# A four-layer transformer kernel on one core: the layer norm at the start of the first two layers done in halves of four tiles, the keys' weights loaded and rounded first

**Profiler page.** How to read it: one execution, slowest core, us unless ns; L and a number is a source line. 1 busy time by engine, 2 the same in 40 slices (tenths; PEclk the granted TensorE clock), 3 DMA queues, 4 the chain that set the end, 5 groups by cost and what they waited for, 6 DMA issues and landing times.

```text
span 2059.5 us, 31304 instructions
## 1 busy us (share of the span) xinstructions
PE 1879.4 (91%) x9714; PEld 1241.4 (60%) x9714; DVE 1383.7 (67%) x3813; ACT 965.7 (47%) x2004; POOL 1232.9 (60%) x1600
## 2 busy tenths in 40 slices
PE   4899999999995899999999989998889999888985
PEld 3555556656594566666666567887556665445554
DVE  7787778777443676666667556456678888776733
ACT  2435444454454555555554534555344544444443
POOL 1668976767735267677678710011357777788743
PEclk9999999999997899999999989999899999999998
DMA  5335222131162434434434220000322322222233
GB/s 145 88 93 146 56 71 50 44 83 39 31 195 67 99 73 112 98 78 108 98 83 103 64 85 21 1 12 4 89 54 56 73 62 63 72 64 75 55 108 102
DMA packets 125966, 155.54 MB, mean 76 GB/s; under 512 B 21880, under 2 KB 66200, under 8 KB 125544
## 3 DMA queue, kind: packets, MB, share of 16 engines
q1 hardware_dynamic: 121704, 145.42, 28.5%
q0 software_dynamic: 4096, 8.12, 1.2%
HBM read 47.84 MB, written 17.40 MB: 32 GB/s over the span
## 4 chain that ended last, share of the span: by engine, by line
PE 60%; POOL 12%; DVE 12%; issue 10%; ACT 4%; DMA 1%; POOLq 0%; SPq 0%; DVEq 0%; ACTq 0%
PE P L841 59%; POOL acc L1604 5%; POOL yd L1621 3%; DVE P L1995 2%; POOL xg L1612 2%; POOL pr L1582 2%; POOL acc L1601 1%; ACT pr L1363 1%; DVE mx L1984 1%; DVE mx L2005 1%; PE P L926 1%; DMA xg<-xs,sidx 1%; DVE qB L1956 1%; PE P L868 1%; DVE bst L1895 0%
## 5 line engine op out<-in xcount | busy, mean ns | idle before, releaser
L1604 POOL TENSOR_TENSOR acc<-acc,pr 128x512 f32<-128x512 f32 (+3 forms) x768 | 678.1, 906 | 61.5 <-ACT pr L1363 37.1
L1363 ACT ACTIVATE pr<-P 128x512 f32<-128x512 f32 (+1 forms) x768 | 396.2, 567 | 312.2 <-PE P L841 306.6
L841 PE MATMUL P<-pr,vt 128*64 128x512 f32 (+3 forms) x2304 | 433.4, 501 | 17.9 <-POOL pr L1582 17.8
L841 PE MATMUL P<-qA,kA 128*128 128x512 f32 (+2 forms) x1024 | 395.7, 390 | 28.6 <-ACT pr L1363 23.1
L1582 POOL TENSOR_SCALAR_AFFINE_SELECT pr<-pr 128x256 f32<-128x256 f32 x384 | 157.9, 411 | 360.4 <-ACT pr L1363 257.0
L841 PE MATMUL P<-qB,kB 128*128 128x512 f32 (+2 forms) x1024 | 367.9, 365 | 0.0
L841 PE MATMUL P<-kA,qA 128*128 128x512 f32 (+2 forms) x1152 | 312.1, 373 | 18.0 <-DVE rd L2043 4.3
L841 PEld LDWEIGHTS P<-qA,kA 128*128 128x128 f32 x1024 | 194.4, 190 | 154.1 <-issue 73.4
L1984 DVE TENSOR_REDUCE mx<-P 128x1 f32<-128x512 f32 x384 | 244.7, 684 | 53.5 <-PE P L841 51.8
L841 PEld LDWEIGHTS P<-pr,vt 128*64 128x64 f32 x2304 | 142.4, 138 | 222.6 <-issue 150.2
L841 PEld LDWEIGHTS P<-kA,qA 128*128 128x128 f32 x1152 | 193.5, 195 | 124.3 <-issue 67.1
(11 more groups left out here) (348 smaller groups left out, 2695.7 us busy)
## 6 DMA issues: line engine op xcount, KB each, us to landing
qA<-hq SPq DMA_DIRECT2D x384, 128.0 KB
kA<-stage SPq DMA_DIRECT2D x158, 128.0 KB
qB<-qB SPq DMA_DIRECT2D x96, 128.0 KB, 2.4
kB<-stage SPq DMA_DIRECT2D x79, 128.0 KB, 2.4
nr<-null_share SPq DMA_DIRECT2D x64, 128.0 KB
yd<-in_c_zero SPq DMA_DIRECT2D x32, 128.0 KB, 2.8
w<-in_L_W SPq DMA_DIRECT2D x16, 256.0 KB, 6.0
xg<-xg SPq DMA_DIRECT2D x24, 129.0 KB
```

Of the source, the lines that this page charges most:

```text
L841: return P.matmul(out, lhs, rhs, start=start, stop=stop)
L1363: S.activation(a.pr[slot][:, r, 512 - wide:512], m.bank[b][:, 512 - wide:512], AF.Exp, scale=0.125).then_inc(s.free[b], 1)
L1604: G.tensor_tensor(acc[:, sl], acc[:, sl], pt[:, sl], ALU.add).then_inc(s.acc, 1)
```

**Old kernel.**

| what | value |
|---|---|
| executions | 2050.78, 2054.17, 2054.45 us, median 2054.17 us |
| the profiled execution | 2061.33 us, span 2059.5 us |
| PE busy | 1879.4 us, 91% of the span |
| DVE busy | 1383.7 us, 67% |
| POOL busy | 1232.9 us, 60% |
| ACT busy | 965.7 us, 47% |
| chain that ended last | PE 60%, POOL 12%, DVE 12%, issue 10%, ACT 4%, DMA 1% |
| granted TensorE clock | 0.961 of full speed |

**Task.**

```python
xn = _layernorm(x)
s = attention(xn)
g = silu(ffn(xn))
x = x + s * g
```

**Modification.** The norm of half 0 is worked in two parts of four tiles (`norm_items`), in layers 0 and 1. In layer 0 the two pieces of the keys' weights are loaded and rounded first, and the first key block (`k`, `radd`, `khi`, `klo`) of rows 0 to 511 is placed behind two query pieces and around the second transpose. The queries' second halves (pieces 5 and 6) are rounded after `q`, `k` and `v` of rows 512 to 1023 have been issued, and the DVE part of `const` after those of rows 0 to 511. The identity has a semaphore and a place of its own among the loads; groups 2 and 3 of `x` are loaded last. In layer 1 group 0 passes through `comb`, `sil` and `xup` before group 1, and `k` and `q` of rows 0 to 511 are placed ahead of the second transpose.

```diff
-PIECES = {0: (("Wq", 0, 512, "wq"), ("Wq", 512, 512, "wq"), ("Wq_rot", 0, 512, "rq"), ("Wq_rot", 512, 512, "rq"),
-              ("Wk", 0, 256, "wk"), ("Wk_rot", 0, 256, "rk"), ("Wv", 0, 256, "wv")),
+PIECES = {0: (("Wk", 0, 256, "wk"), ("Wk_rot", 0, 256, "rk"), ("Wq", 0, 512, "wq"), ("Wq_rot", 0, 512, "rq"),
+              ("Wv", 0, 256, "wv"), ("Wq", 512, 512, "wq"), ("Wq_rot", 512, 512, "rq")),
...
-def norm_order(L, h):
-    return [("ln1", L, h), ("lnr", L, h), ("ln2", L, h)] + [("xT", L, g) for g in (2 * h, 2 * h + 1)]
+def norm_tiles(kind, *k):
+
+    if kind == "aln1":
+        return 8 * k[0], 8 * k[0] + 8
+    L, h, *c = k
+    return (8 * h + 4 * c[0], 8 * h + 4 * c[0] + 4) if c else (8 * h, 8 * h + 8)
+
+
+def norm_items(L, h, c):
+    return [(kind, L, h, c) for kind in ("ln1", "lnr", "ln2")]
...
 def whole_order():
     od = Order()
-    od.extend([("xld", 0), ("xld", 1), ("const",)] + [("wld", 0, i) for i in range(4)] + [("xld", 2), ("xld", 3)])
-    od.extend([("wld", 0, i) for i in range(4, 7)] + [("ald", 0), ("rtld", 0)])
-    od.extend(norm_order(0, 0))
-    od.extend([("wsp", 0, i) for i in range(len(PIECES[0]))])
-    attention_order(od, 0, behind_first(), late_norm(0))
+    od.extend([("xld", 0), ("idld",), ("xld", 1)] + [("wld", 0, i) for i in range(4)] + [("ald", 0)])
+    od.extend([("wld", 0, i) for i in range(4, 7)] + [("cld",), ("xld", 2), ("xld", 3), ("rtld", 0)])
+    od.extend(norm_items(0, 0, 0) + [("ln1", 0, 0, 1), ("wsp", 0, 0), ("wsp", 0, 1), ("xT", 0, 0), ("lnr", 0, 0, 1), ("ln2", 0, 0, 1)])
+    od.extend([("wsp", 0, 2), ("wsp", 0, 3), ("k", 0, 0, 0, 0), ("radd", 0, "k", 0, 0, 0), ("xT", 0, 1), ("khi", 0, 0, 0, 0),
+               ("klo", 0, 0, 0, 0), ("wsp", 0, 4)])
+    attention_order(od, 0, behind_first(), late_norm(0), [[("const",)], [], [("wsp", 0, 5)], [("wsp", 0, 6)]])
...
-    od.extend(update_order(0, (0, 1)) + norm_order(1, 0))
+    od.extend(update_order(0, (0,)) + [("comb", 0, 1)] + norm_items(1, 0, 0)[:1] + [("sil", 0, 1), ("xup", 0, 1)])
+    od.extend(norm_items(1, 0, 0)[1:] + [("ln1", 1, 0, 1), ("xT", 1, 0)] + norm_items(1, 0, 1)[1:])
+    od.extend([("k", 1, 0, 0, 0), ("khi", 1, 0, 0, 0), ("klo", 1, 0, 0, 0), ("q", 1, 0, 0, 0), ("xT", 1, 1)])
...
             if kind == "xT":
                 L, g = k
-                w.wait_ge(s.const, 1)
-                w.wait_ge(s.xn_v, 4 * od.nth("ln2", L, g // 2))
-                w.wait_ge(s.xn_a, 4 * od.nth("ln2", L, g // 2))
+                w.wait_ge(s.id_in, 16)
+                w.wait_ge(s.xn_v, pl.normed[L, g])
+                w.wait_ge(s.xn_a, pl.normed[L, g])
...
             elif kind == "close":
+                w.wait_ge(s.const, 1)
...
             elif kind in ("ln1", "aln1"):
-                lo, h = 8 * k[-1], 8 * k[-1] + 8
+                lo, h = norm_tiles(*item)
                 if kind == "ln1":
                     if k[0] == 0:
-                        w.wait_ge(s.x_in[2 * k[1]], 16)
-                        w.wait_ge(s.x_in[2 * k[1] + 1], 16)
+                        for g in range(lo // 4, h // 4):
+                            w.wait_ge(s.x_in[g], 16)
                     else:
-                        w.wait_ge(s.xup, od.nth("xup", k[0] - 1, 2 * k[1] + 1))
+                        w.wait_ge(s.xup, od.nth("xup", k[0] - 1, h // 4 - 1))
```

More of the change, by code:

```diff
@@ L715, in signals @@
     s.pool, s.kqz, s.radd, s.sel, s.acc, s.ab0, s.resid = one("pool_step"), one("kqz"), one("radd"), one("sel"), one("acc"), one("ab0"), one("resid")
-    s.x_in, s.const_in, s.rt_in, s.a_in, s.w_raw = some("x_in", 4), one("const_in"), one("rt_in"), one("a_in"), some("w_raw", 7)
+    s.id_in, s.x_in, s.const_in, s.rt_in, s.a_in, s.w_raw = one("id_in"), some("x_in", 4), one("const_in"), one("rt_in"), one("a_in"), some("w_raw", 7)
     s.zx, s.zy = {0: one("zx0"), 3: one("zx3")}, {0: one("zy0"), 3: one("zy3")}
@@ L746, in __init__ @@
                     used[slot] += 1
+        self.normed, n = {}, 0
+        for it in od.items:
+            if it[0] == "ln2":
+                lo, hi = norm_tiles(*it)
+                n += (hi - lo) // 2
+                self.normed |= {(it[1], g): n for g in range(lo // 4, hi // 4)}
         self.adds, n = {}, 0
@@ L1118, in run @@
                 bb, = k
-                w.wait_ge(s.xn_v, 4 * od.nth("ln2", 2, bb))
-                w.wait_ge(s.xn_a, 4 * od.nth("ln2", 2, bb))
+                w.wait_ge(s.xn_v, pl.normed[2, 2 * bb])
+                w.wait_ge(s.xn_a, pl.normed[2, 2 * bb])
                 w.wait_ge(s.free[b], uses)
@@ L1257, in run @@
             elif kind in ("lnr", "aln1"):
-                lo, h = 8 * k[-1], 8 * k[-1] + 8
-                if k not in ((0, 1), (1, 1), (3, 1)):
+                lo, h = norm_tiles(*item)
+                if k not in ((0, 1), (1, 1), (3, 1), (0, 0, 1), (1, 0, 1)):
                     S.preload_act_table_set("natural_log_exp_and_others")
@@ L1265, in run @@
             elif kind == "ln2":
-                L, h = k
+                lo, hi = norm_tiles(*item)
                 w.wait_ge(s.shift, od.nth(*item))
-                for n in range(8 * h + 1, 8 * h + 8, 2):
+                for n in range(lo + 1, hi, 2):
                     S.activation(m.xf[:, n, :], m.x[:, n, :], AF.Identity, bias=m.vc[:, n:n + 1], scale=m.vb[:, n:n + 1]).then_inc(s.xn_a, 1)
@@ L1627, in run @@
                 sl = slice(4 * g, 4 * g + 4)
-                w.wait_ge(s.xn_v, 4 * od.nth("ln2", 2, g // 2))
-                w.wait_ge(s.xn_a, 4 * od.nth("ln2", 2, g // 2))
+                w.wait_ge(s.xn_v, pl.normed[2, g])
+                w.wait_ge(s.xn_a, pl.normed[2, g])
                 w.wait_ge(s.a2_bias, g // 2 + 1)
@@ L1671, in run @@
                 Y.dma_start(m.x[:, 4 * g:4 * g + 4, :], xv[:, 4 * g:4 * g + 4, :]).then_inc(s.x_in[g], 16)
-            elif kind == "const":
-                Y.dma_start(m.ident[:], d["c_ident"]).then_inc(s.const_in, 16)
+            elif kind == "idld":
+                Y.dma_start(m.ident[:], d["c_ident"]).then_inc(s.id_in, 16)
+            elif kind == "cld":
                 Y.dma_start(m.maskQ[:, 384:512], d["c_maskQ"]).then_inc(s.const_in, 16)
@@ L1873, in run @@
             if kind == "const":
-                w.wait_ge(s.const_in, 48)
+                w.wait_ge(s.const_in, 32)
                 V.memset(m.maskQ[:, 0:384], 0.0)
@@ L1901, in run @@
             elif kind == "ln2":
-                L, hf = k
-                lo, h = 8 * hf, 8 * hf + 8
-                w.wait_ge(s.root, od.step["ln1", L, hf])
+                lo, h = norm_tiles(*item)
+                w.wait_ge(s.root, od.step[("ln1",) + k])
                 newton(lo, h)
```

**Predicted.** PE sets the pace in the long stages; the change touches two chains of short DVE, ACT and PE steps. Layer 0's 2.6 plus layer 1's 2.3 make 4.9 us: 2054.17 - 4.9 = 2049.3 us, range 2046.0 to 2053.8.

**Effect.** The kernel needs nearly the same time, 0.24% less.

The changed kernel takes 2051.47 us, median of 20 runs (2044.94 to 2055.2), beside 2055.51 us for the kernel before, median of the 20 runs set beside them. The ratio is 0.9976, with a 95% interval of 0.9968 to 0.9985: a gain of 0.24%, or 4.9 us of 2055.5 (3.1 to 6.6). The profiled execution after took 2051.95 us with a span of 2050.2; that of before, 2061.33, lies above all 20 of these runs of its kernel, so the two profiles are compared place by place and not by their ends.

What follows compares the result with a forecast made beforehand.

Steps and rivals of the forecast that it cites:

- likeliest case: The prediction's own forecast: 4.9 us gained, 2049.3 us within 1.5 us; chance 0.60.
- The held Newton step: Layer 0's norm: two Newton steps go through, POOL's long MEMSET holds the third until 9.30 us.
- Rival 1: Nothing is held by the MEMSET in layer 0: 3 us more, 7.9 in all, 2046.3 us; chance 0.10.
- The first sine: Layer 0's opening: waits for DVE and runs at 16.85 us, not 20.83, a gain of 4.0.
- The mask: Layer 0: now written between values and second sine, where DVE has no gap; 0.45 us lost.
- The query pieces ahead of the maxima: Layer 0: two query pieces, 1.24 us, stand ahead of the first maximum, where DVE idled 0.34; 0.9 lost.
- The first maximum: Layer 0: comes 2.6 us earlier (34.4), from 4.0 - 0.1 - 0.45 - 0.9 = 2.55.
- The tables: Loads the first sine waits for: landed by about 13 us at 296 GB/s, with 4 us to spare.
- Layer 1: Start of layer 1: first product 3.4 us earlier, values' copy 2.3 earlier; gain 2.3 us.
- The second transposes ahead of the values: Layer 1: the second four transposes now stand ahead of the values and take back 1.1 us.
- Rival 2: One gain swallowed, by late query pieces or tables (layer 0) or ACT (layer 1): 2051.6 or 2051.9 us; chance 0.20.
- Rival 3: Slower clock: PE's mean in the 66 to 560 us stage falls to 0.97, costing 9.9 us: 2059.2; chance 0.10.

Runs made afterwards that it cites:

- e3: Changed kernel with POOL's five clears of layer 0 held back until DVE has written its four normalized tiles of half 0; 0.9966 of the kernel before.
- e5: Changed kernel with the mask written right behind the first statistics, its wait for the constants moved to the first maximum; 2050.18 us beside 2055.93.
- e8: Changed kernel with both POOL's late clearing in layer 0 and the early mask; 0.9961 of the kernel before.
- e1: Changed kernel with layer 1's start as before, so only the new opening; 2054.98 us beside 2058.14, ratio 0.9989.
- e9: Kernel before with POOL's clearing in layer 0 held back until the first group's normalized tiles are written; 2056.63 us beside 2056.99.
- e2: Changed kernel with layer 0's opening as before, so only the new start of layer 1; 2054.42 us, ratio 0.9984 to the kernel before.

**Why the prediction was right, and where it missed.**

The forecast was a gain of 4.9 us, 0.9976 of the time before; measured was 0.9976 (0.9968 to 0.9985). The likeliest case came. Step by step:

- **The held Newton step**: forecast from 6 to 9.30, measured 6.17 to 9.32. The prediction took from two rows of before that the two `TENSOR_TENSOR` go through and the `TENSOR_SCALAR` is held, and the trace shows that: 0.16 at 5.98, 3.15 at 6.17. The lock rule of the Trainium skill (SBUF — State Buffer, "SBUF: two separate sides") has a two-port VectorE operation wait for the whole of a GpSimd instruction, and the trace agrees, with the end of the step at 9.32 behind that of the `MEMSET` at 9.29. Rival 1 is dead. Its price was 3 us: e3 shows 3.0 at the tiles, but 2.3 at the first maximum, as a load was the next to wait for.
- **The first sine**: 16.85 forecast, 16.74 measured; the second 4.08 after it (3.99 before, 0.1 forecast). The mask cost 0.49 (forecast 0.45) by the row, 0.51 by e5. The query pieces ahead of the maxima cost 0.77 (0.9).
- **The first maximum**: 2.55 earlier in the sum, 2.29 measured. The term that is missing is the stall of 0.43 us between cosine and addition. The sum had nothing for it, as no row of before shows one; the smaller price of the query pieces made up a third of it.
- **The tables** were to be there by 13 with 4 us to spare. The last of them, `wo`, was issued at 7.6 and landed 7.6 later, at 15.2, so the margin was 1.5. Its load, and the busy time up to its landing:

```profile
L1727 SPq DMA_DIRECT2D wo<-in_L_Wo x1: 573/573/573, 7.6 to 7.6; - x1
...
DMA to landing us min/median/max: 7.6/7.6/7.6
```

```profile
0.00:15.20 15.20, 2.94 (x9) 2.21 (x10) 9.84 (x35) 5.16 (x13) 8.63 (x9) 1.00 0.84 259
```

The rate was right (288 GB/s from 2 to 13 us, 296), the step from bytes to a landing was not. By 15.2 us 259 x 15.2 kB make 3.9 MB that had moved, where the loads up to `wo` are 3.16 MB (the prediction has 3.05). So some 0.8 MB of loads issued later must have moved beside it. (Ahead of the tables stood fourteen loads in the kernel before, not twelve.) This had no effect on the changed kernel, but took 0.6 to 0.9 us from e3 and e8, where `wo` landed at 14.4 and 14.6.

- **Layer 1**: first product 3.4 earlier forecast (3.3 by the prediction's own rows, 667.62 less 664.31), 3.5 measured in the pair and 3.2 between the means of eight and three traces. The second transposes ahead of the values were priced at 1.1 and cost 0.7. The values' copy comes 20.2 us after the read (mean of the eight) where it came 22.6 (mean of before, e1 and e9), 2.4 earlier where 2.3 was forecast. At the first row of maxima it is about 3, or 2.2 at the same clock, with the scatter of 1. ACT, the rival's bound, was not late: its root of group 0 was there at 656.7, for the Newton step at 656.96.
- **Rival 2**: neither gain was swallowed. e1 and e2 show one each, both apart from no change.
- **Rival 3**: the opening did get a lower clock (0.84 for 0.92), and the stage behind it kept its 0.99 with 479.82 us of PE; nothing of the loss came.
- **What no rival held**: the difference of the two profiled executions, 9.4 us, is twice the gain. Some 2 to 3 us of it lie in the expert stretch, which is the same program in both.

So layer 0 came 0.3 us short and layer 1 between even and 0.8 over. By these marks the sum is 4.5 to 5.3, and that the total hit the tenth is luck: each of these differences from the forecast is smaller than the measurement's uncertainty of 1.8 us.

**What to carry to other kernels.**

When a chain is moved earlier, look at what the other engines do at the new time: a clear on POOL that cost 1.0 us at the old place cost 3 at the new one, and making it wait was worth as much at the first maximum (2.3 us) as the new opening itself. After each such step ask for the next cover: here it was the clear, then a 512 KB load that shared its semaphore with those needed early. For a gain of a few us, time marks from the nearest common event (the read that starts a stretch) in several executions, and put those with the same granted clock side by side; one pair of whole spans was off by as much as the effect.

**What the runs showed of the hardware.**

- A `MEMSET` on POOL that covers one partition (1x4096) held a DVE `TENSOR_SCALAR` of 128x4 elements for 3.0 us, while DVE's `TENSOR_TENSOR` and POOL's `MEMSET` ran side by side.
- DVE idled 0.43 us more than elsewhere between two dependent instructions of its own in eight kernels, at a place that went away when two instructions were put ahead. The cause is open.
- The same program from the first read on took 34.35 to 36.71 us in eight executions, with granted clocks of 0.77 to 1.00 in one window of 15 us. The full stages of before and after had 0.99 and 1.00.
- The 512 KB load of `wo` in the opening took 7.6 us from its issue to its landing in the changed kernel and 7.2 in e3, with the others beside it, where the first loads of `x` (256 KB each) took 2.9 to 3.3.
